# Last drain of a staged attention kernel: one ScalarE read-out moved ahead of an exponential, unread products in TensorE's waits, and the last tile's expert layer cut into blocks of 128

## The edit

It has three parts. ScalarE's first exponential (tile 0) moves from step 34 to step 35, behind the read-out of the normalised tile 31 and the read-out of position products 22. TensorE gets nine products of a zero tile that nothing reads: two behind the wait for the last Gram read-out and four ahead of the wait for `m` in step 32, and three in step 35 behind the wait for the values of the last tile. The feed of tile 31 is cut by blocks of 128 of its 640 hidden columns: VectorE makes each block from two `scalar_tensor_tensor` operations of 64 columns (third product times gate times first one), without GpSimd's product by the gates; TensorE turns each block into a bank of its own, ScalarE reads each out alone, and the five products with w2 follow one by one, mixed with those of tile 30; the results of tiles 30 and 31 go to banks of their own, and the turning of tile 30 is put between the second and third w2 product of tile 29.

```diff
         both = psum[:, 6 * 512:8 * 512].rearrange("p (f n) -> p f n", f=2)
         pos_ps_t, et_ps_t = both[:, :, 0:2 * P], both[:, :, 2 * P:4 * P]
         s_ps_t = psum[:, 0:HG * 512].rearrange("p (g n) -> p g n", g=HG)[:, :, 0:P]
+        LAST = TILES - 1
+        PARTS = [0, 1, CHUNKS - 1, 2, 3]
+        last_part = {0: bank[0][:, 0:P], 1: bank[2][:, 0:P], CHUNKS - 1: bank[6][:, P:2 * P], 2: bank[4][:, 0:P], 3: bank[7][:, 0:P]}
+        f_bank = {LAST - 1: bank[1], LAST: bank[3]}
         o_ps_t, a_ps_t, cnt_ps_t = ymc_bank[:, 0:HG * OW], xnt_ps_t, xt_ps_t
 
 
...
                              "eql_done", "cmp_done", "rank_done", "gates_done"))
         sgg_done, h_done, ht_ps, ht_done, f_ps, x_out = (
             sem(n) for n in ("sgg_done", "h_done", "ht_ps", "ht_done", "f_ps", "x_out"))
+        part_done, part_ps, part_kept = sem("part_done"), sem("part_ps"), sem("part_kept")
         out_stored = [sem("out_stored0"), sem("out_stored1")]
 
         x_tok = x.rearrange("(t b) s d -> (b s) t d", b=BT)
...
                 if on(0):
                     pool.wait_ge(ve3_done, i + 1)
                     pool.tensor_tensor(rs3[:, slot:slot + 1], ve3[:, slot:slot + 1], half[:], ALU.pow).then_inc(rs3_done, 1)
-                if on(2):
+                if on(2) and i - 2 < LAST:
                     pool.wait_ge(sg_done, i - 1)
                     pool.wait_ge(gates_done, i - 1)
                     pool.tensor_tensor(sgg[:, slot, :].rearrange("p (e n) -> p e n", e=EXPERTS), sg[:, slot, 0:FR].rearrange("p (e n) -> p e n", e=EXPERTS),
...
             act.activation(warm[:], half[:], ACT.Copy)
             act.wait_ge(weights_in, 16)
             act.wait_ge(cols_set, 4)
+
+            def exponential(t):
+                act.wait_ge(z_done, t + 1)
+                if t >= 2:
+                    act.wait_ge(et_ps, t - 1)
+                act.activation(e_sb[:, t % 2, :], z_sb[:, t % 2, :], ACT.Exp, scale=1.0 / math.sqrt(HD)).then_inc(e_done, 1)
 
             def keep_positions(p):
                 act.wait_ge(p_ps, p + 1)
...
                     act.activation(xnt[:, slot, :], xnt_ps_t, ACT.Identity, bias=W("beta"), scale=W("gamma")).then_inc(xnt_done, 1)
                     if i > TILES:
                         keep_positions(i - POS_AT - 1)
+                    if is_step(i, TILES + 3):
+                        exponential(0)
                 if on(0):
                     act.wait_ge(g_ps, 2 * i + 2)
                     act.activation(g_sb[:, slot, 2:4, :], gram_bank[1][:, 0:2 * GW].rearrange("p (b n) -> p b n", b=2), ACT.Copy).then_inc(g_done, 1)
...
                     if on(4):
                         act.wait_ge(o_ps, i - 3)
                     act.activation(et[:, slot, :, :].rearrange("p (f h) n -> p f (h n)", f=2), et_ps_t, ACT.Copy).then_inc(et_done, 1)
-                if on(1):
-                    act.wait_ge(z_done, i)
-                    if on(3):
-                        act.wait_ge(et_ps, i - 2)
-                    act.activation(e_sb[:, other, :], z_sb[:, other, :], ACT.Exp, scale=1.0 / math.sqrt(HD)).then_inc(e_done, 1)
+                if on(1) and i > 1:
+                    exponential(i - 1)
                 if TILES + 3 <= i + MERGE < TILES + POS_AT:
                     keep_positions(i + MERGE - POS_AT)
                 if is_step(i, TILES + 1):
...
 
             merged(cross, POS_AT + 1, attend, MERGE, 1)
             turn()
-            for i in range(TURN, TILES + 3):
+            for i in range(TURN, TILES + 2):
                 feed(i)
+            act.wait_ge(f_ps, LAST - 1)
+            for n, c in enumerate(PARTS):
+                act.wait_ge(part_ps, n + 1)
+                act.activation(ht[:, LAST % 2, P * c:P * c + P], last_part[c], ACT.Copy).then_inc(part_kept, 1)
 
         @block.vector
         def _(dve):
...
                 if on(6):
                     residual(i - 6)
 
+            def add_feed(t):
+                dve.wait_ge(f_ps, t + 1)
+                dve.tensor_tensor(at(x_all, t), f_bank.get(t, bank[5])[:, 0:D], at(x_all, t), ALU.add).then_inc(x_out, 1)
+
+            def last_parts():
+
+                n = LAST % 2
+                dve.wait_ge(ht_ps, LAST - 1)
+                dve.wait_ge(sg_done, TILES)
+                dve.wait_ge(w3_ps, TILES)
+                dve.wait_ge(gates_done, TILES)
+                for c in PARTS:
+                    if c == CHUNKS - 1:
+                        dve.tensor_tensor(hh[:, n, FR:FF], bank[2 + 2 * n][:, EXPERTS + FS:SW], sg[:, n, FR:FF], ALU.mult).then_inc(part_done, 1)
+                    else:
+                        for e in range(2 * c, 2 * c + 2):
+                            r = slice(HID * e, HID * e + HID)
+                            last = dve.scalar_tensor_tensor(hh[:, n, r], bank[1 + 6 * n][:, r], gates[:, n, e:e + 1], sg[:, n, r], ALU.mult, ALU.mult)
+                        last.then_inc(part_done, 1)
+
             def feed(i, slot, on):
                 other = (slot + 1) % 2
                 L = lg[:, slot, :]
                 mine = L.unsqueeze(2).broadcast_to([P, EXPERTS, EXPERTS])
                 theirs = L.unsqueeze(1).broadcast_to([P, EXPERTS, EXPERTS])
-                if on(5):
-                    dve.wait_ge(f_ps, i - 4)
-                    dve.tensor_tensor(at(x_all, i - 5), bank[5][:, 0:D], at(x_all, i - 5), ALU.add).then_inc(x_out, 1)
+                if on(5) and i - 3 != LAST:
+                    add_feed(i - 5)
+                if on(3) and i - 3 == LAST:
+                    last_parts()
+                    add_feed(i - 5)
                 if is_step(i, 4):
                     residual(TILES - 2)
                 if on(1):
...
 
                     dve.wait_ge(shared_ps, i - 1)
                     dve.tensor_tensor(L, bank[2 + 2 * slot][:, 0:EXPERTS], ROW("rb"), ALU.add).then_inc(lg_done, 1)
-                if on(3):
+                if on(3) and i - 3 < LAST:
                     if on(5):
                         dve.wait_ge(ht_ps, i - 4)
                     dve.wait_ge(sg_done, i - 2)
...
                     dve.tensor_tensor(cmp_eq[:, slot], cmp_eq[:, slot], W("lower").rearrange("p (a b) -> p a b", a=EXPERTS), ALU.mult).then_inc(eql_done, 1)
                 if is_step(i, 4):
                     residual(TILES - 1)
-                if on(3):
+                if on(3) and i - 3 < LAST:
                     dve.wait_ge(w3_ps, i - 2)
                     dve.wait_ge(sgg_done, i - 2)
                     dve.tensor_tensor(hh[:, other, 0:FR], bank[1 + 6 * other][:, :], sgg[:, other, :], ALU.mult).then_inc(h_done, 1)
...
                     pe.wait_ge(xt_done, j + 1)
                     pe.wait_ge(g_done, 2 * j + 1)
                     mm(qt_ps_t, W("xwq"), x1t[:, slot, :], start=True, stop=True).then_inc(qt_ps, 1)
+                if is_step(j, TILES):
+                    pe.wait_ge(g_done, 2 * TILES)
+                    keep_warm(1, 2)
                 if on(4):
                     pe.wait_ge(xnt_done, j - 3)
                     mm(q_ps_t, W("awq"), xnt[:, slot, :], start=True, stop=True)
...
                         key_bias()
                         gram_values()
                         value_sums()
+                if is_step(j, TILES):
+                    keep_warm(1, 4)
                 if on(1):
                     pe.wait_ge(m_done, j)
                     if on(4):
...
                     projected(j - 6, j - 4)
                 if on(3):
                     summed(j - 3)
+                if is_step(j, 2):
+                    pe.wait_ge(v_done, TILES)
+                    keep_warm(4, 3)
                 if TILES + 3 <= j + MERGE < TILES + POS_AT:
                     positions(j + MERGE - POS_AT)
 
...
                 pe.wait_ge(x3t_done, cap(t + 3))
                 nc.tensor.transpose(bank[6][:, P:2 * P], hh[:, t % 2, 4 * P:FF], ident).then_inc(ht_ps, 1)
 
+            def down_part(t, c, first, last):
+                done = mm(f_bank.get(t, bank[5])[:, 0:D], ht[:, t % 2, c * P:(c + 1) * P], W("w2")[:, c * D:(c + 1) * D], start=first, stop=last)
+                if last:
+                    done.then_inc(f_ps, 1)
+
             def down(t):
                 if t >= 1:
                     pe.wait_ge(x_out, t)
                 for c in range(CHUNKS):
-                    last = mm(bank[5][:, 0:D], ht[:, t % 2, c * P:(c + 1) * P], W("w2")[:, c * D:(c + 1) * D],
-                              start=(c == 0), stop=(c == CHUNKS - 1))
-                last.then_inc(f_ps, 1)
+                    down_part(t, c, c == 0, c == CHUNKS - 1)
+
+            def part_turned(n):
+                c = PARTS[n]
+                pe.wait_ge(part_done, n + 1)
+                nc.tensor.transpose(last_part[c], hh[:, LAST % 2, c * P:(c + 1) * P], ident).then_inc(part_ps, 1)
+
+            def last_down(n):
+                pe.wait_ge(part_kept, n + 1)
+                down_part(LAST, PARTS[n], n == 0, n == CHUNKS - 1)
+
+            def finish():
+
```

(30 more changed lines are left out.)

## The program it belongs to

```python
# x: (128 batches, 32 tokens, 128), ctx: (128, 257, 128), all float32
def xattn(q, k, v):                      # 16 heads of 8, no softmax
    Q, K, V = split(q @ wq.T + bq), split(k @ wk.T + bk), split(v @ wv.T + bv)
    ctx = where(mask, -inf, Q @ K.T / sqrt(8)) @ V
    x = q + merge(ctx) @ wo.T + bo
    return ln_g * normalise(x) + ln_b

def attn(x):                             # relative-position attention, softmax
    xn = normalise(x) * gamma + beta
    q, k, v = xn @ Wq.T + bq, xn @ Wk.T + bk, xn @ Wv.T + bv
    score = ((q + u) @ k.T + rel_shift((q + v_bias) @ p.T)) / sqrt(8)
    return merge(softmax(score) @ v) @ Wout.T + bout

def ffn(x):                              # 8 experts, the best 2 by router; 2 shared
    gates = softmax(top2_only(x @ router_w + router_b))
    expert = lambda w1, w3, w2: silu(x @ w1) * (x @ w3) @ w2     # 128 -> 64 -> 128
    return sum_e(gates_e * expert_e) + shared_0 + shared_1

x = x + xattn(norm(x), ctx, ctx)
x = x + attn(norm(x))
x = x + ffn(norm(x))
```

## Where the time went without the edit

| what | us |
|---|---|
| median of three runs | 442.88 (441.88 to 444.13) |
| the profiled execution, its own time | 441.04 |
| its span in the profile | 439.2 |
| TensorE busy over the span | 415.4 (95%) |
| VectorE, ScalarE, GpSimd busy | 354.1, 229.8, 208.7 |
| TensorE busy in 205 to 210, 210 to 215, 215 to 220, 220 to 225 us (of 5.00 each) | 3.93, 4.96, 2.66, 3.48 |
| TensorE busy from 430.0 us to the end (of 9.2) | 5.13 |
| granted TensorE clock, every stretch | 1.00 |

### One profiled run, no edit

How to read it: one execution, slowest core, us unless ns; L and a number is a source line. 1 busy time by engine, 2 the same in 40 slices (tenths; PEclk the granted TensorE clock), 3 DMA queues, 4 the chain that set the end, 5 groups by cost and what they waited for, 6 DMA issues and landing times.

```text
span 439.2 us, 18996 instructions
## 1 busy us (share of the span) xinstructions
PE 415.4 (95%) x7182; PEld 327.2 (74%) x7182; DVE 354.1 (81%) x1493; ACT 229.8 (52%) x625; POOL 208.7 (48%) x400
## 2 busy tenths in 40 slices
PE   8989999999999999999779898898999999999996
PEld 8869999988888888887445565665577766766774
DVE  4687898877787887777766788887799999999994
ACT  2326665544544544454577777776444444443442
POOL 4245544445445534533566568775243344334331
PEclk9999999999999999999999999999999999999999
DMA  8795323455345567564255554420000000000000
GB/s 228 233 271 167 85 81 98 113 160 136 117 150 148 137 167 217 159 164 116 82 174 150 120 139 101 114 71 1 9 19 14 19 18 16 18 19 19 13 20 25
DMA packets 53770, 45.07 MB, mean 103 GB/s; under 512 B 4876, under 2 KB 43696, under 8 KB 53552
## 3 DMA queue, kind: packets, MB, share of 16 engines
q1 hardware_dynamic: 52992, 43.62, 35.6%
q10 hardware_dynamic: 688, 0.23, 0.2%
HBM read 31.16 MB, written 10.58 MB: 95 GB/s over the span
## 4 chain that ended last, share of the span: by engine, by line
PE 85%; DMA 5%; issue 3%; DVE 2%; ACT 1%; SPq 1%; POOL 1%; ACTq 0%; DVEq 0%; POOLq 0%
PE psum L1242 8%; PE psum L1226 6%; PE psum L1227 6%; PE psum L992 6%; PE psum L1082 6%; PE psum L993 6%; PE psum L1135 4%; PE psum L1234 4%; PE psum L1176 4%; PE psum L1154 3%; PE psum L1221 3%; PE psum L1195 3%; PE psum L1184 3%; PE psum L1064 3%; PE psum L1055 3%
## 5 line engine op out<-in xcount | busy, mean ns | idle before, releaser
L442 POOL TENSOR_TENSOR arena<-arena,half 128x1 f32<-128x1 f32 x32 | 17.6, 549 | 88.3 <-DVE arena L733 88.3
L507 POOL TENSOR_TENSOR arena<-arena,half 128x1 f32<-128x1 f32 x32 | 17.6, 549 | 76.4 <-DVE arena L956 76.4
L992 PE MATMUL psum<-arena 128*128 128x129 f32 x256 | 49.7, 275 | 0.5 <-DMA arena<-in_ctx_main 0.5
L993 PE MATMUL psum<-arena 128*128 128x129 f32 x256 | 49.5, 274 | 0.0
L830 DVE SCALAR_TENSOR_TENSOR arena<-row_sb,arena,psum 128x128 f32<-128x128 f32 x128 | 35.9, 342 | 14.7 <-PE psum L1082 14.5
L534 ACT ACTIVATE pos_st<-psum 128x512 f32<-128x512 f32 x32 | 19.1, 597 | 47.1 <-PE psum L1135 46.9
L1242 PE MATMUL psum<-w_sb,arena 128*128 128x128 f32 x320 | 41.2, 275 | 2.0 <-ACT arena L618 1.7
L501 POOL TENSOR_TENSOR arena<-arena 128x512 f32<-128x512 f32 x32 | 33.5, 1048 | 19.1 <-issue 9.1
L1242 PEld LDWEIGHTS psum<-w_sb,arena 128*128 128x128 f32 x320 | 38.3, 191 | 4.0 <-ACT arena L618 2.2
L992 PEld LDWEIGHTS psum<-arena 128*128 128x128 f32 x256 | 40.3, 197 | 0.7 <-DMA arena<-in_ctx_main 0.7
L993 PEld LDWEIGHTS psum<-arena 128*128 128x128 f32 x256 | 38.7, 191 | 0.0
(11 more groups left out here) (152 smaller groups left out, 1178.8 us busy)
## 6 DMA issues: line engine op xcount, KB each, us to landing
arena<-in_ctx_main SPq DMA_DIRECT2D x31, 512.0 KB, 4.6
pos_scratch<-pos_st SPq DMA_DIRECT2D x32, 256.0 KB, 3.1
pos_sb<-pos_scratch SPq DMA_DIRECT2D x128, 64.0 KB, 2.2
k_blk<-k_all SPq DMA_DIRECT2D x64, 32.0 KB
out_x<-x_all SPq DMA_DIRECT2D x32, 64.0 KB, 1.6
pos_sb<-in_mask SPq DMA_DIRECT2D x1, 1028.0 KB, 9.4
w_sb<-in_weights SPq DMA_DIRECT2D x1, 964.0 KB, 7.0
arena<-piece_scratch SPq DMA_DIRECT2D x60, 9.1 KB
```

The source lines that it names most:

```text
L992: mm(o, c_sb[:, slot, b, 0, 0:D], c_sb[:, slot, b, 0, :], start=n == 0, stop=False)
L993: mm(o, c_sb[:, slot, b, 1, 0:D], c_sb[:, slot, b, 1, :], start=False, stop=False)
```

## Expected

It took TensorE's waits for ScalarE, in the cross-stage drain and at the end, as the bound where the change acts. 442.88 - 1.1 (drain) - 2.1 (tail) + 0.2 (unread products) = 439.9 us, range 438.2 to 441.4.

## Measured

The whole change was timed in two jobs. In the second it was 439.22 us beside 442.85 us, ratio 0.9906 (0.9873 to 0.9940). So it is faster, by 0.53% (2.3 us of 442.88) by the first and 0.94% (4.2 us) by the second; the intervals share 0.9927 to 0.9940. One execution of the kernel before in the first job, at 772.56 us, is left out of the ratio. The medians of that job lie 4.35 us apart (0.98%), more than its interval allows; the text goes by the ratio, which is the smaller gain.

A forecast was written before the change was run, and what follows sets the result against it.

The forecast's parts named there:

- the drain of the cross stage: Read-out of normalised tile 31 goes ahead of the first exponential: 1.4 us gained, 0.3 lost again later, 1.1 us net.
- the tail: End of the kernel: block-wise feed of tile 31 ends it at 434.7 instead of 436.83, 2.1 us earlier.
- 0.2 back for the unread products: Nine unread products on TensorE take 1.2 us together, most inside waits, so 0.2 us is charged.
- 1.4 us was forecast for it: Cross-stage drain: q and k of tile 31 start 1.8 us earlier; limits by the exponential and ScalarE's queue leave 1.4.
- the clock was already granted in full: TensorE's clock was taken as fully granted before the change, so the sum got no gain from it.
- The unread products give nothing back: With the clock already granted in full, the nine unread products on TensorE were to bring no gain.
- 0.14 us each: Time of each of the nine unread products on TensorE, from ten products taking 1.38 us.
- the chain through VectorE's blocks would end last: Tile 31's gates at 431.50, VectorE 2.1 us, last block about 433.7; turning, read-out and last product end at 434.7.
- The 0.3 us to be lost in waits for position loads: After the cross-stage drain, later waits for position loads were to take back 0.3 of the 1.4 us gained.

## Looking back

### Why the prediction was right in direction and wrong in its steps

The forecast was 439.9 us, 3.0 us less than before: 1.1 from the drain of the cross stage, 2.1 from the tail (the feed of tile 31), 0.2 back for the unread products, and nothing for the clock. The whole change came out at a ratio of 0.9947 to the kernel before in one job, 2.3 us less (1.4 to 3.2), and 0.9906 in another, 4.2 us less. That the sum lay near is in part luck: each of its terms was off, and they offset each other.

- **The main cause of the gain is the first exponential, moved on ScalarE behind the read-out of the normalised tile 31; it was seen but undersized.** Alone it made the kernel 0.80% faster (ratio 0.992, 0.9892 to 0.9948; 3.5 us), where 1.1 was forecast. The order itself was costed well: 1.4 us was forecast for it, and 1.46 us less (5.41 instead of 6.87) lie between the first score addition and the position products behind the first turned weights. Most of the rest goes with the clock, as the next point shows.
- **The step that failed is "the clock was already granted in full", so that the sum had no term for it.** It was read from one profiled execution, with a granted clock of 1.00 and 441.04 us, one of the quick ones. In 33 of 41 later executions of the same kernel the mean clock was below 0.9985. The fall itself was traced in two kernels with the same drain. In the one with the new tail TensorE idles for 1.74 us, and then the granted clock is 0.50 for some ten microseconds, which lengthens the stretch of four score additions from 11.06 to 13.76 us. The moved exponential closes the hole, and the clock was granted in full in all 6 executions of that change alone, in all 12 of the whole change without the products, and in 24 of 28 of the whole change. Taken together, 55 of 65 executions of kernels with the hole had a lower clock and 4 of 46 of those in which the order closes it. Seven unread products put into the hole of the old kernel gave 0.9971 (0.9942 to 1.0001) without any new order and cut the lower clock to 5 of 12 executions; that is about 1.3 us, if it is more than noise. With the 1.46 us of the order it makes 2.8 of the 3.5 us; the other 0.7 is not assigned, and 2.8 lies within the interval of 2.3 to 4.8. The Trainium skill, TensorE: Matmul & The Clock Gate, section "What's actually happening", has the same two levels (1.2 and 2.4 GHz) and says that activity is what releases the throttle, and that the count of slow products at a kernel's start varies between its runs. By that rule a hole in TensorE's work may cost more than its length; the runs here agree, as 1.74 us of hole were followed by 10.2 us at 0.50.
- **"The unread products give nothing back" held, but 0.2 us for them was too little, and 0.14 us each was a misreading.** The rows count instructions, two to a product of this type, so that one takes 0.22 us: the first two products, four instructions, start at 206.92 and the next group at 207.36. Alone they brought neither time (1.0009) nor clock (below in 11 of 12 executions), and none of them stands in the hole. In the whole change they cost 1.2 us by the ratios on one chip (0.9906 with, 0.9880 without; the intervals overlap, and the medians are 1.5 us apart). Of this the traces show 0.31 us in step 32 and 0.39 in the drain, and the rest behind it.
- **The tail's mechanism was right and its 2.1 us too large: it gave 1.42 us**, from 5.54 to 4.12 us between the last gates and the last addition, the same within 0.02 us in each trace that has it. What was wrong here is that the chain through VectorE's blocks would end last. VectorE's work from the first block to the last took 1.8 us and was over at 432.88 us, but TensorE turned the last block only at 433.71, 0.83 us later, because it was busy with its own work: five turnings at 0.11 us and ten products with w2 at 0.22 us are 2.75 of the 3.15 us from 431.68 to 434.83. The waits before were replaced by TensorE's own work, five of the ten products being those of tile 30.
- **The 0.3 us to be lost in waits for position loads is not shown.** With the unread products the lead over the profiled execution before shrank on the way to the first gates, from 1.14 to 0.53 us and in a second trace from 1.13 to 0.16. Without them it did not: 1.71 us at the third score addition became 1.76 with the exponential alone, and 2.20 and 1.69 with the tail added. What varies from trace to trace in the attention stage is gaps in TensorE's work in which it waits for nothing that the profile names (from 230 to 300 us 6.4 us before, 5.9 with the exponential alone, 6.2 and 6.5 in the whole change, 5.6 and 5.8 without its products, 8.3 with the hole filled). In all traces such gaps lie 256 TensorE instructions, or a multiple of that, apart, so an inserted product also shifts where they fall; why they come there stays open.

As to sums: the exponential's 0.80% and the tail's 0.49% make 1.29%; the kernel that has both and no products was 0.91% and 1.20% faster in the two jobs, which the intervals allow.

### What to carry to other kernels

A hole of 1.7 us in TensorE's work can cost the hole and then a slower clock behind it; look at the mean granted clock of many executions, not of the one that was profiled, before saying that the clock is no issue. Ahead of a late-coming input, put into an in-order engine's queue the short read-out that TensorE waits for. Products that nobody reads helped here only inside the hole, and elsewhere they were plain work; once a tail is cut into blocks, add up the engine that serves all of them, as it ends last.

### What the runs showed of the hardware that was not expected

- The kernel before ran on one chip with a mean granted clock of 0.999 to 1.00 in some executions and 0.981 to 0.996 in others. Mean times were 443.04 us (18 executions with the clock below 0.9985) and 441.53 us (5 without) in one job, and 443.43 (15) and 440.87 us (3) in another, 1.5 and 2.6 us apart. Where the clock falls was traced in kernels with the same drain: to 0.50 from 218.5 to 228.7 us with the new tail alone, from 219.8 to 223.2 with the unread products alone.
- With unread products ahead of the hole and behind it the clock still fell, but it was back within about 4 us (0.64 in 219 to 222 us, 0.80 in 222 to 225, 1.00 from 225), where in the trace without them 0.50 was granted up to 228 us. In that one pair of traces the products shortened the slow stretch; the time of the kernel did not gain by it.
- In the whole change TensorE breaks off inside a group of 32 score products, after 22 of them in both of its traces (0.28 and 0.30 us), in a group that runs through in the seven other traces.
- All 79 breaks of more than 0.2 us (0.2 to 1.3 us, 4.9 to 7.0 us in each trace) in which TensorE waited for nothing that the profile names lie, in all nine traces, 256 of its instructions or a multiple of that apart (give or take one), counted with weight loads and semaphore instructions. None comes after 305 us, in the feed stage.
